# Two graph layers of DiGCN and one of masked attention: adjacency also as a turned input, epsilon as a column of the squares, a new order of work

## The edit

- The host also gives the adjacency turned, with its diagonal as a 129th column (`adj_turned`). The kernel loads this in place of the natural one for the DiGCN layers; the transpose on TensorE goes. VectorE masks the loaded tile rather than a PSUM bank, and GpSimd copies one column where it multiplied by the identity. The dot product of the diagonal now takes the identity as its operand and the column as its scale.
- The epsilon term of the DiGCN layer norm: the tile of the context gets two more columns, of which the first holds the total times `sqrt(D * 1e-12)` and the second a constant 2^-60. ScalarE's sum of squares runs over 386 columns and so gives D times the variance plus epsilon. Squaring the total and the variance on VectorE go; `sqrt(D)` is put into the weights of the norm at the start.
- The PSUM banks are dealt out anew, and the order within a step is laid out anew on all engines and on the DMA queue (the hunks of ScalarE and GpSimd, which only permute their calls, are left out below).

```diff
@@ -39,7 +39,7 @@
 ONE_SCALE = 2.0 ** 15
 VAL_SCALE = 2.0 ** -19
 SMALLEST = 2.0 ** -30
-TINY = 2.0 ** -120
+ROOT_TINY = 2.0 ** -60
 EXPONENT_BITS = 0x7F800000
 HIGHEST = 3.0e38
 
...
@@ -153,7 +154,7 @@
 
 
         x_in = sb("x_in", [128, 2, D])
-        adj_in = sb("adj_in", [128, 2, 128])
+        adj_in = sb("adj_in", [128, 2, 129])
         x_res = sb("x_res", [128, 2, D])
         adj_late = sb("adj_late", [128, 2, 128])
         h_nat = [sb(f"h_nat{s}", [128, D]) for s in range(3)]
...
@@ -208,14 +209,14 @@
 
 
         banks = [ctx.enter_context(nc.psum_tensor(f"bank{i}", [128, 512], F32)) for i in range(8)]
-        u_ps = [banks[4][:, 0:128], banks[3][:, 0:128]]
-        adjT_ps, expT_ps = banks[6][:, 0:128], banks[0][:, 0:128]
-        val_ps = [(banks[5], banks[4], banks[2]), (banks[3], banks[5], banks[6])]
-        ctx_ps = [banks[3], banks[2]]
-        q_ps, k_ps, v_ps = banks[1], banks[0], banks[4]
-        s_ps = [banks[0], banks[1], banks[2], banks[7]]
-        pv_ps = banks[2][:, 0:H * (HD + 1)]
-        wo_ps = banks[5][:, 0:D]
+        u_ps = [banks[2][:, 0:128], banks[2][:, 0:128]]
+        expT_ps = banks[1][:, 0:128]
+        val_ps = [(banks[5], banks[4], banks[0]), (banks[3], banks[4], banks[7])]
+        ctx_ps = [banks[3], banks[5]]
+        q_ps, k_ps, v_ps = banks[1], banks[5], banks[0]
+        s_ps = [banks[0], banks[5], banks[6], banks[1]]
+        pv_ps = banks[7][:, 0:H * (HD + 1)]
+        wo_ps = banks[2][:, 0:D]
 
 
 
...
@@ -322,8 +322,8 @@
                 i = 2 * g.pair + g.parity
                 if g.back(2).begun():
                     sp.wait_ge(adj_diag_made, g.back(2).done())
-                    sp.wait_ge(adjT_done, g.back(2).done())
-                sp.dma_start(adj_in[:, g.parity, :], adj[bass.ds(i, 1), :, :].rearrange("a n m -> n (a m)")
+                    sp.wait_ge(side_adj_made, g.back(2).done())
+                sp.dma_start(adj_in[:, g.parity, :], adj_turned[bass.ds(i, 1), :, :].rearrange("a n m -> n (a m)")
                              ).then_inc(adj_loaded[g.parity], 16)
 
             def load_x_again(g):
...
+                    turn_probs(3, g5)
                     turn_probs(1, g5)
-                    turn_probs(3, g5)
-                if g3.exists():
-                    turn_h(2, v_done, g3)
+                if g2.exists():
+                    load_x_again(g2)
+                if g5.exists():
+                    turn_probs(2, g5)
+                if g3.exists():
+                    turn_h(2, qk_done[1], g3)
+                if g5.exists():
+                    turn_o(g5)
                 if t.exists():
                     turn_h(0, val_done[0][SELF], t)
-                if g5.exists():
-                    turn_o(g5)
-                if g3.exists():
-                    load_adj_again(g3)
                 if g1.exists():
                     turn_h(1, u_done[1], g1)
+                if g2.exists():
+                    load_adj_again(g2)
                 if g5.exists():
                     store(g5)
 
...
@@ -450,10 +451,13 @@
             pool.memset(v_hi[:, :, :], 1.0).then_inc(consts_made, 1)
             pool.memset(v_lo[:, :, :], 0.0).then_inc(consts_made, 1)
             pool.memset(half_neg[:, :], -0.5).then_inc(consts_made, 1)
+            pool.memset(one_col[:, :], 1.0).then_inc(consts_made, 1)
+            for l in range(L):
+                pool.memset(ctx_sb[l][:, :], ROOT_TINY).then_inc(consts_made, 1)
             pool.memset(least[:, :], SMALLEST).then_inc(consts_made, 1)
...
@@ -463,7 +467,7 @@
             def rstd_of(s, g, var_made):
 
                 pool.wait_ge(var_made, g.done())
-                pool.tensor_tensor(rstd[s][:, :], var2[s][:, :], half_neg[:, :], ALU.pow).then_inc(rstd_made[s], 1)
+                pool.tensor_tensor(rstd[s][:, :], (squares[s - 1] if s in (1, 2) else var2[s])[:, :], half_neg[:, :], ALU.pow).then_inc(rstd_made[s], 1)
 
             def scale_adj(g):
 
@@ -478,7 +482,8 @@
                 pool.wait_ge(adj_loaded[g.parity], g.loads())
                 if g.back(2).begun():
                     pool.wait_ge(diag_made[1], g.back(2).done())
-                pool.tensor_tensor(adj_diag[:, g.parity, :], adj_in[:, g.parity, :], ident[:, :], ALU.mult).then_inc(adj_diag_made, 1)
+                pool.tensor_tensor(adj_diag[:, g.parity, :], adj_in[:, g.parity, 128:129], one_col[:, :],
+                                   ALU.mult).then_inc(adj_diag_made, 1)
 
             def residual_and_bias(g):
                 pool.wait_ge(res_step[0], g.done())
...
@@ -570,8 +576,9 @@
 
             def squares_of(l, g):
                 act.wait_ge(ctx_made[l], g.done())
-                if g.back(1).begun():
-                    act.wait_ge(ctx_var_made[l], g.back(1).done())
+                act.wait_ge(total_step[l][1], g.done())
+                if g.back(1).begun():
+                    act.wait_ge(rstd_made[1 + l], g.back(1).done())
                 act.activation(square_junk[:, :], ctx_sb[l][:, :], ACT.Square,
                                accum_out=squares[l][:, :]).then_inc(squares_made[l], 1)
 
...
@@ -769,10 +775,10 @@
 
             def adj_sides(g):
 
-                dve.wait_ge(adjT_done, g.done())
+                dve.wait_ge(adj_loaded[g.parity], g.loads())
                 if g.back(2).begun():
                     dve.wait_ge(sides_made[1], g.back(2).done())
-                dve.tensor_tensor(side_adj[:, g.parity, :, :], adjT_ps.unsqueeze(1).broadcast_to([128, 2, 128]),
+                dve.tensor_tensor(side_adj[:, g.parity, :, :], adj_in[:, g.parity, 0:128].unsqueeze(1).broadcast_to([128, 2, 128]),
                                   side_mask[:, :, :], ALU.mult).then_inc(side_adj_made, 1)
 
             def attn_sides(l, g):
@@ -792,7 +798,7 @@
             def soft_diagonal(l, g):
                 dve.wait_ge(exp_done[l], g.done())
                 dve.wait_ge(adj_diag_made, g.done())
-                dve.tensor_tensor_reduce(diag_junk[l][:, :], e_u[l][:, :], adj_diag[:, g.parity, :], 1.0, 0.0,
+                dve.tensor_tensor_reduce(diag_junk[l][:, :], e_u[l][:, :], ident[:, :], adj_diag[:, g.parity, :], 0.0,
                                          ALU.mult, ALU.add, row[l][:, 3:4]).then_inc(diag_made[l], 1)
 
             def rest_of_total(l, g):
@@ -805,14 +811,10 @@
 
                 dve.wait_ge(total_step[l][0], g.done())
                 dve.wait_ge(ctx_done[l], g.done())
-                dve.tensor_scalar(weighted_sum[l][:, 1:2], ctx_ps[l][:, D:D + 1], weighted_sum[l][:, 0:1], eps_l[l], ALU.add,
+                if g.back(1).begun():
+                    dve.wait_ge(squares_made[l], g.back(1).done())
+                dve.tensor_scalar(ctx_sb[l][:, D:D + 1], ctx_ps[l][:, D:D + 1], weighted_sum[l][:, 0:1], eps_l[l], ALU.add,
                                   ALU.mult).then_inc(total_step[l][1], 1)
-
-            def total_squared(l, g):
-
-                dve.wait_ge(total_step[l][1], g.done())
-                dve.tensor_scalar(weighted_sum[l][:, 2:3], weighted_sum[l][:, 1:2], weighted_sum[l][:, 1:2], TINY, ALU.mult,
-                                  ALU.max).then_inc(total_step[l][2], 1)
 
             def digcn_ctx(l, g):
 
@@ -821,7 +823,7 @@
                 dve.wait_ge(ctx_done[l], g.done())
                 if g.back(1).begun():
                     dve.wait_ge(squares_made[l], g.back(1).done())
-                dve.scalar_tensor_tensor(ctx_sb[l][:, :], self_val[l][:, :], row[l][:, 3:4], ctx_ps[l][:, 0:D],
+                dve.scalar_tensor_tensor(ctx_sb[l][:, 0:D], self_val[l][:, :], row[l][:, 3:4], ctx_ps[l][:, 0:D],
                                          ALU.mult, ALU.add).then_inc(ctx_made[l], 1)
 
             def shift(l, g):
@@ -847,17 +849,10 @@
                 dve.scalar_tensor_tensor(out_sb[:, g.parity, :], wo_ps, out_scale, x1_bo[:, g.parity, :], ALU.mult,
                                          ALU.add).then_inc(out_made, 1)
 
-            def digcn_var(l, g):
-
-                dve.wait_ge(squares_made[l], g.done())
-                dve.wait_ge(total_step[l][2], g.done())
-                dve.tensor_scalar(var2[1 + l][:, :], squares[l][:, :], 1.0 / D, weighted_sum[l][:, 2:3],
-                                  ALU.mult, ALU.add).then_inc(ctx_var_made[l], 1)
-
             def digcn_scale(l, g):
 
                 dve.wait_ge(rstd_made[1 + l], g.done())
-                dve.scalar_tensor_tensor(ln_t[l][:, :], ctx_sb[l][:, :], rstd[1 + l][:, :], lnw[:, l, :],
+                dve.scalar_tensor_tensor(ln_t[l][:, :], ctx_sb[l][:, 0:D], rstd[1 + l][:, :], lnw[:, l, :],
                                          ALU.mult, ALU.mult).then_inc(ctx_scaled[l], 1)
 
             def residual(g):
...
@@ -945,98 +940,91 @@
             def step(t):
                 g1, g2, g3, g4, g5 = t.back(1), t.back(2), t.back(3), t.back(4), t.back(5)
                 if g4.exists():
-                    v_biased(g4)
+                    head_scores(2, g4)
```

(367 more changed lines are left out.)

39 lines of the change are left out of this document (17 added, 22 removed).

## The program it belongs to

```python
# x (128 graphs, 128 nodes, 384), adj (128, 128, 128) of zeros and ones; two blocks, each on relu(layernorm(x))
# block 1, DiGCN, two layers in a row:
u = einsum('bid,bjd->bij', h, h) / sqrt(D)
a = softmax(u);  delta = a * adjacency
attn = delta / (sum(delta, -1, keepdims=True) + 1e-10)
hl, hs, hr = h @ wl.T + b_l, h @ ws.T + b_s, h @ wr.T + b_r
ctx = einsum('bij,bjd->bid', attn * upper, hl) + diagonal(attn)[..., None] * hs \
    + einsum('bij,bjd->bid', attn * lower, hr)
h = relu((ctx - mean) / sqrt(var + 1e-12) * g + beta)
# block 2, attention of 12 heads of 32, the adjacency added to the scores as a bias:
a = softmax(where(all(a == 0), -inf, q @ k.T * SCALE + adj))   # nan -> 0
o = a @ v;  out = o @ Wo.T + bo
# x = x + block 1;  x = x + block 2
```

## Where the time went without the edit

| | us |
|---|---|
| median of 3 runs | 2794.02 |
| lowest, highest | 2791.47, 2796.77 |
| the profiled execution's own time | 2791.28 |
| its span in the profile | 2789.6 |
| TensorE busy in the span | 2667.2 (96%) |
| VectorE busy | 2348.0 (84%) |
| ScalarE busy | 2083.4 (75%) |
| GpSimd busy | 1151.8 (41%) |

### Its profile

The page is one execution under the profiler, slowest core; times in us unless marked ns, Lnnn a source line. Parts: engine busy times, 40 slices in busy tenths (PEclk is TensorE's granted clock), DMA queues, the critical chain, the costliest instruction groups (busy, mean ns, idle before and its releaser), DMA issues.

```text
span 2789.6 us, 96458 instructions
## 1 busy us (share of the span) xinstructions
PE 2667.2 (96%) x29696; PEld 1830.8 (66%) x29696; DVE 2348.0 (84%) x10196; ACT 2083.4 (75%) x7819; POOL 1151.8 (41%) x1555
## 2 busy tenths in 40 slices
PE   0899999999999999999999999999999999999994
PEld 0466666666666666666666667666666666666663
DVE  7588888888888888888888888888888888888884
ACT  1377787777777777777777778777777777787774
POOL 0144444444444444444444444444444444444442
PEclk9999999999999999999999999999999999999996
DMA  3256445545455455454555544544555545545544
GB/s 109 44 105 118 107 108 117 108 110 111 108 115 109 108 117 110 109 113 108 114 108 108 117 108 108 117 108 110 111 108 114 109 108 117 110 108 115 108 107 73
DMA packets 917091, 301.35 MB, mean 108 GB/s; under 512 B 830518, under 2 KB 917052, under 8 KB 917052
## 3 DMA queue, kind: packets, MB, share of 16 engines
q1 hardware_dynamic: 916332, 300.87, 49.6%
q10 hardware_dynamic: 720, 0.01, 0.0%
HBM read 74.21 MB, written 25.17 MB: 36 GB/s over the span
## 4 chain that ended last, share of the span: by engine, by line
PE 93%; DVE 3%; DMA 1%; issue 1%; SPq 1%; POOL 0%; ACT 0%; DVEq 0%; POOLq 0%; ACTq 0%
PE bank L1130 26%; PE bank L1131 25%; PE bank L1132 25%; PE bank L1171 12%; PE bank L1197 3%; PE bank L1147 2%; PE bank L1160 1%; PE bank L1164 0%; DMA pT<-prob_hl 0%; DMA hT<-h_split 0%; DVE bounds L713 0%; SPq L372 0%; DVE wd_raw L1046 0%; DVE wd_lo L723 0%; DVE w_sum L1044 0%
## 5 line engine op out<-in xcount | busy, mean ns | idle before, releaser
L1130 PE MATMUL bank<-wd_hi,hT 128*128 128x384 f16 x2304 | 755.0, 328 | 3.9 <-DMA hT<-h_split 3.9
L1131 PE MATMUL bank<-wd_lo,hT 128*128 128x384 f16 x2304 | 753.7, 327 | 0.0
L1132 PE MATMUL bank<-wd_hi,hT 128*128 128x384 f16 x2304 | 753.4, 327 | 0.0
L494 POOL TENSOR_TENSOR prob_hl<-prob,prob_hl 128x384 f16<-128x384 f32 x512 | 500.9, 979 | 242.9 <-ACT prob_hl L627 235.1
L584 ACT ACTIVATE prob<-score_neg,shifted_top 128x128 f32<-128x128 f32 x1536 | 499.1, 392 | 5.2 <-DVE shifted_top L838 5.2
L466 POOL TENSOR_TENSOR rstd<-var,half_neg 128x1 f32<-128x1 f32 x512 | 283.1, 553 | 497.2 <-DVE var L739 271.8
L594 ACT ACTIVATE score_junk<-score_neg 128x128 f32<-128x128 f32 x1536 | 452.5, 301 | 0.0
L898 DVE CUSTOM_DVE_ANT_0 score_neg<-bank,adj_s,scl 128x128 f32<-128x128 f32 x1536 | 438.5, 347 | 1.4 <-issue 1.3
L555 ACT ACTIVATE h_split<-h_nat 128x384 f16<-128x384 f32 x384 | 198.3, 516 | 296.0 <-DVE h_nat L747 292.6
L1130 PE MATMUL bank<-hT,wm_hi 128*128 128x128 f16 x2304 | 394.1, 220 | 2.5 <-DMA hT<-h_split 2.5
L1132 PE MATMUL bank<-hT,wm_lo 128*128 128x128 f16 x2304 | 394.2, 220 | 0.0
(11 more groups left out here) (156 smaller groups left out, 7013.5 us busy)
## 6 DMA issues: line engine op xcount, KB each, us to landing
x_in<-in_x SPq DMA_DIRECT2D x128, 192.0 KB, 2.7
x_res<-in_x SPq DMA_DIRECT2D x128, 192.0 KB, 2.4
out<-out_sb SPq DMA_DIRECT2D x128, 192.0 KB, 1.9
adj_in<-in_adj SPq DMA_DIRECT2D x128, 64.0 KB, 2.2
adj_late<-in_adj SPq DMA_DIRECT2D x128, 64.0 KB, 2.0
pT<-prob_hl SPq DMA_TRANSPOSE x512, 2.8
hT<-h_split SPq DMA_TRANSPOSE x384, 2.7
wd_raw<-in_w_digcn SPq DMA_DIRECT2D x6, 576.0 KB, 8.4
```

Source lines behind the costliest of these rows:

```text
L494: pool.tensor_tensor(prob_hl[:, r, 1], prob[:, r], prob_hl[:, r, 0], ALU.subtract).then_inc(prob_lo_made[r], 1)
L1130: pe.matmul(out_ap, a_hi, b_hi, start=first, stop=False)
L1131: pe.matmul(out_ap, a_hi, b_lo, start=False, stop=False)
L1132: return pe.matmul(out_ap, a_lo, b_hi, start=False, stop=last)
```

## Forecast, written ahead of the run

TensorE, busy throughout the steady part, was taken to bound the kernel: 2794 - 15 (adjacency transpose) + 5 (partly bare float32 weight load) - 2 (shorter drain) gives 2782 us, range 2768 to 2800 us.

## Measured

Slower: a run takes 0.65% more time than it did.

The kernel after takes 2812.02 us (median of 4 runs, 2810.74 to 2812.80) against 2793.47 us before: a ratio of 1.0065, 95% interval 1.0047 to 1.0082. It is slower by 0.65%, where 0.4% faster was forecast.

A forecast was written before the change was run, and what follows sets the result against it.

The forecast's parts named there:

- TensorE sets the time in the steady part, and only its stream counts: Between 1000 and 2000 us TensorE is busy throughout; only what leaves its stream, or a new stall in it, changes the period.
- The transpose of the adjacency holds TensorE for 0.12 us, 15 us in all: Removing this operation from TensorE saves 0.12 us a graph, not the listed 0.28 us: 15 us over 128 graphs.
- The new place of the transpose of the exponentials costs 0.04 us a graph, 5 us: On TensorE, one 191 ns float32 weight load may lie partly bare behind 33-column matmuls: 0.04 us a graph, 5 us.
- The new order puts no stall into TensorE's stream: In TensorE's steady part, the sum to 2782 us holds no term for a wait caused by the new order.
- the strongest way to the other side: VectorE delivers turned h or low halves of q and k late: 0.2 us a graph, 26 us, about 2808 us; slower at 0.14.
- Start and drain move by 2 us for the better: Outside the steady part TensorE idles 122 us; a slightly shorter drain takes 2 us off.

## Review

### Why the forecast of a gain turned into a loss

The main cause: in the new order TensorE comes to the graph scores of the next graph, which go into the PSUM bank of the output projection, while VectorE is still reading that bank, and stands 0.18 us in every graph. With the graph scores issued nine matmuls later and nothing else on TensorE changed (on ScalarE their exponential two operations later), the kernel took 2791.4 us instead of 2812.0 us. That is 20.7 us, more than the whole loss of 18.5 us. A smaller cost stands beside it, 0.08 us a graph: the load of the first float32 weights is no longer covered by the matmul ahead of it. Together they outweigh the true gain, 0.115 us a graph for the transpose of the adjacency.

Point by point:

- **TensorE sets the time in the steady part, and only its stream counts.** Held. Taking four small operations of VectorE a graph away, with all else as before, left 2793.2 us against 2793.3 us, while VectorE had 24 us per ms less to do.
- **The transpose of the adjacency holds TensorE for 0.12 us, 15 us in all, though its row says 0.28 us.** Held. With the turned input alone the kernel took 2776.6 us, 16.6 us less (11 to 21 us by its interval), and TensorE's step was 0.114 us shorter, 14.6 us over 128 graphs. The start of the next matmul, not the length in the row, was the right reading.
- **The new place of the transpose of the exponentials costs 0.04 us a graph, 5 us.** The mechanism was right, the size was off by half. The transpose costs 109 ns in both places; but the float32 products now come behind matmuls of 33 columns, which start every 25 ns, and their block takes 2682 ns instead of 2602 ns. The load of their weights takes 190 ns and was thought to lie bare for 40 ns; it was 80 ns, 10 us in all. With three matmuls of 384 columns put between the two, the block was back at 2598 ns and the kernel at 2803.1 us. Nothing had to be put there before, as the transpose itself stood ahead of the products and covered the load: the new place of the transpose costs nothing, the place it left does. The Trainium skill (TensorE: Matmul & The Clock Gate, Weight-path perf modes — Fast Weight Load (FWL) and DoubleRow) says that float32 weights are excluded from the fast weight load; the trace agrees in so far as the float32 load takes 190 ns and the float16 load 98 ns.
- **The new order puts no stall into TensorE's stream.** This is the step that failed: the sum has no term for a wait in the new order, and what was there is 0.18 us in every graph. A stall was named as the strongest way to the other side, 0.2 us a graph and 2808 us, with VectorE handing over the turned h or the low halves of q and k too late. The size came near by luck: it was assumed and not worked out, and the cause is another. The turned h had landed 2.3 us before the graph scores needed it, the head scores, which take q and k, followed the biases after 0.02 us as before, and VectorE was not late at the bank: it started on it 0.13 us after the projection's end. The diff shows the wait. It makes `wo_ps` and `u_ps[0]` the same bank 2, puts `out_made` in front of `graph_scores(0, t)`, and leaves only the biases and the head scores between `project_out` and that wait. From the start of the projection's last matmul the stream gets to the graph scores after 0.26 + 0.02 + 0.75 = 1.03 us (the step to the biases, the biases, the head scores as they took before). The other side needs 0.33 us for the matmul, 0.13 us until VectorE starts, 0.62 us for its read and 0.13 us until TensorE starts: 1.21 us. The difference is the 0.18 us that was measured. The first three of the four, 1.08 us, can be read in the trace of before (last matmul of the projection at 1016.08 us, VectorE's read of it from 1016.54 to 1017.16 us), and they alone are more than 1.03 us. Before, the next to write into that bank were the biases, behind the projection of the values, which takes 1.56 us by itself, and nothing was waited for.
- **Start and drain move by 2 us for the better.** They moved the other way: the fill has 0.6 us more, and from the last transpose of the exponentials to the end it is 68.2 us instead of 65.1 us. The cause stays open, and so does whether it is the change at all. With the stall taken out the drain was 68.3 us; but with the turned input alone, in the old order, it was 67.8 us too. All of these are from one profiled execution each, and the executions of the kernel before differ by up to 5.3 us.

The sum as measured, by the steady step: -115 ns for the transpose, +179 ns for the bank, +80 ns for the weight load and +1 ns for the rest give +145 ns, 17 us over the 118 steps from the tenth graph on, and some 4 us for fill, drain and the few steps at either end that keep another pace; the two spans differ by 21.5 us. Without the stall the step of a graph was 20.68 us, and without the bare load another 0.083 us less, which as an estimate is 20.59 us for both together (not run): just what the turned input alone reached in the old order, 20.59 us. By this estimate the new order brought nothing of its own to TensorE.

The Trainium skill (PSUM — Partial Sum Buffer, PSUM bank collisions raise a hardware error) says that two engines must not use one bank in the same partitions at once, even at different bytes. So by that page the wait can't be dropped by putting the scores into the bank's unused columns 384 to 511; that was not tried, and no run here shows a collision.

### What to carry to other kernels

Where one engine is busy all the time and the order is laid out anew, take each wait in front of it as a race and add up both sides from rows: what the engine does between the producer and the wait, against the tail of the producer, the consumer's read and the semaphores. If two stages share a PSUM bank, put work for other banks between them that is longer than the time until the bank is read out; here that was 1.21 us from the start of the last matmul to the next write. A stall of 0.11 us of idle time in each step was listed in no view of waits here, so compare the starts of the matmuls block by block. And look at what stood ahead of a float32 weight load before you move it: here 109 ns of one matmul covered it, and matmuls that start every 25 ns did not.

### What was not expected of the hardware

- VectorE's dot product for the diagonal became slower when its per-graph operand shrank from a 128-wide tile to one column given as the scale. The groups of VectorE between 1000 and 2000 us, first of the kernel with the epsilon column alone (old form), then of that with the turned adjacency alone (new form):

```profile
L797 DVE CUSTOM_DVE_ANT_0 diag_junk<-e_u,adj_diag 128x128 f32<-128x128 f32 x96 | 27.1, 282 | 0.0
```

```profile
L798 DVE CUSTOM_DVE_ANT_0 diag_junk<-e_u,ident,adj_diag 128x128 f32<-128x128 f32 x98 | 33.6, 343 | 0.0
```

  282 ns against 343 ns, twice a graph. Two things changed at once, the other operand (the identity) and the scale (a column for a constant), and which of them costs the time was not separated. Off the path it costs nothing here.
- To mask the adjacency VectorE took 418 ns from SBUF with the turned adjacency alone and 418 ns from PSUM with the epsilon column alone (422 ns in the kernel before): leaving the bank gave its operation nothing.
- TensorE's step repeats to 3 ns over some 96 graphs also where it waits for VectorE, as the wait is for a chain that TensorE itself started. That a step is so even is no sign that the stream has no stall.
